# A selective-state recurrence laid out as 8 channels x 16 states on the partitions

### What is the reference?

```python
# DI = 256 channels, 16 states, 16 sequences of 128 tokens
dt = softplus(dt_low @ W_dt.T + b_dt)          # (B, L, DI)
A = -exp(A_log)                                # (DI, 16)
def step(h, inp):
    dt_t, B_t, C_t, x_t = inp
    dA = exp(dt_t[..., None] * A)
    dBx = dt_t[..., None] * B_t[:, None, :] * x_t[..., None]
    h = dA * h + dBx
    y = einsum('bdn,bn->bd', h, C_t)           # sum over the 16 states
    return (h, y)
_, ys = lax.scan(step, h0, xs)
y = ys + xconv * Dp
out = (y * silu(z)) @ W_out.T
```

### What was edited?

The 256 channels x 16 states become 32 units of 8 channels x 16 states, one unit on the 128 partitions, 512 columns wide. For each unit TensorE spreads dt and u = dt * x from the 8 channel rows to the 128 partitions by a float32 matmul each (it reads 32 rows), ScalarE takes the exponential in place in PSUM, VectorE multiplies by B (projected directly in repeated form) and scans with the decay read from PSUM, GpSimd multiplies by C, and TensorE sums over the states into 32 rows of PSUM with a second 0/1 matrix. The sums are issued one unit at a time, four units behind the spreads; the ring of products has four buffers. The three-part bf16 form of B and C and its VectorE steps are gone. The first half of the channels gets its skip and gate inside the loop. The feed-forward's pieces are woven in at other places, with one hidden bank instead of two. The memsets of d_a are gone; the columns where a sequence starts get dt = 0 instead, after u is made, and the exponential leaves these columns at the spread zero.

```diff
+ND, NU, NM, NHC = 3, 2, 3, 4
+Y_LAG = 4
...
+        DREP, UREP = [ps[:, i, :] for i in (6, 0, 1)], [ps[:, i, :] for i in (7, 4)]
...
-            def project_bc(g):
-                w_bc3 = W("w_bc3").rearrange("p (j r) -> p j r", j=HALVES)
+            def project_bc(g, i):
+                w = W("w_c" if i else "w_b").rearrange("p (j r) -> p j r", j=HALVES)
+                if i:
+                    pe.wait_ge(m_bc, g * 2 + 1)
                 for j in range(HALVES):
-                    mm = nc.tensor.matmul(MBC[0:PARTS * 2 * STATE, :], w_bc3[:, j, :], xconv[:, j, :],
-                                          start=(j == 0), stop=(j == HALVES - 1))
+                    mm = nc.tensor.matmul(MBC, w[:, j, :], xconv[:, j, :], start=(j == 0), stop=(j == HALVES - 1))
                 mm.then_inc(m_xdbl, 1)
...
-            def spread_bc(g, n):
-                if n == 0:
-                    pe.wait_ge(m_bc, g + 1)
-                if n >= NBC:
-                    pe.wait_ge(m_dbx, g * STATE + n - NBC + 1)
-                nc.tensor.matmul(MBB[n % NBC], sel[:, n, :], bc[:, :], start=True, stop=True).then_inc(m_bb, 1)
-                if n >= NBC:
-                    pe.wait_ge(m_cs, g * STATE + n - NBC + 1)
-                nc.tensor.matmul(MCB[n % NBC], sel[:, STATE + n, :], bc[:, :], start=True, stop=True).then_inc(m_cb, 1)
+            def spread_unit(g, i):
+                j, b, r = i // (ROWS * GRP), i // GRP % ROWS, i % GRP
+                rows = slice(32 * r, 32 * r + 32)
+                onto = W("spread")[rows, b * 128:(b + 1) * 128]
+                if i % (ROWS * GRP) == 0:
+                    pe.wait_ge(m_dtz, g * 2 + j + 1)
+                if i >= ND:
+                    pe.wait_ge(m_h, g * UNITS + i - ND + 1)
+                nc.tensor.matmul(DREP[i % ND], onto, dt[rows, j, :], start=True, stop=True,
+                                 tile_position=(32 * r, 0)).then_inc(m_drep, 1)
+                if i >= NU:
+                    pe.wait_ge(m_dbx, g * UNITS + i - NU + 1)
+                nc.tensor.matmul(UREP[i % NU], onto, u[rows, j, :], start=True, stop=True,
+                                 tile_position=(32 * r, 0)).then_inc(m_urep, 1)
+            def gather_unit(g, i):
+                j, b, r = i // (ROWS * GRP), i // GRP % ROWS, i % GRP
+                pe.wait_ge(m_hc, g * UNITS + i + 1)
+                nc.tensor.matmul(MY[32 * r:32 * r + 32, j, :], W("gather")[:, b * 32:(b + 1) * 32], hc[i % NHC][:, :],
+                                 start=(b == 0), stop=(b == ROWS - 1), tile_position=(0, 32 * r)).then_inc(m_y, 1)
...
-                def add_y(n):
-                    pe.wait_ge(m_hc, g * SUMS + n + 1)
-                    for j in range(HALVES):
-                        mm = nc.tensor.matmul(MY[:, j, :], ident, hc[n % NM][:, j, :], start=(n == 0), stop=(n == SUMS - 1))
-                    mm.then_inc(m_y, 1)
-                first = NBC
-                if before is None:
-                    for n in range(NBC):
-                        spread_bc(g, n)
-                else:
+                first = 0
+                if before is not None:
                     first = len(SPREAD)
                     pe.wait_ge(xT_ready[4], before * SG + SG)
-                for n in range(SUMS + Y_LAG):
-                    if first <= n + NBC < STATE:
-                        spread_bc(g, n + NBC)
-                    if n >= Y_LAG:
-                        add_y(n - Y_LAG)
+                for i in range(first, UNITS):
+                    spread_unit(g, i)
+                    if i >= Y_LAG:
+                        gather_unit(g, i - Y_LAG)
                     if before is not None:
                         for f in range(FFN_TILES):
-                            if F_HIDDEN[f] == n:
+                            if F_HIDDEN[f] == i:
                                 ffn_hidden(before, f)
-                        if n == F_OUT:
+                        if i == F_OUT:
                             ffn_out(before)
-                    if n == FIRST_KV:
-                        if before is None:
-                            pe.wait_ge(rest_in, 16)
-                        keys_and_values("x0", g, 0).then_inc(kv0, 1)
+                if before is None:
+                    pe.wait_ge(rest_in, 16)
+                pe.wait_ge(m_h, g * UNITS + UNITS)
+                keys_and_values("x0", g, 0).then_inc(kv0, 1)
+                for i in range(UNITS - Y_LAG, UNITS):
+                    gather_unit(g, i)
...
-            def decay_and_c(g, n):
-                if n == 0:
-                    act.wait_ge(m_dt, g * 2 + 2)
-                if n >= NM:
-                    act.wait_ge(m_h, g * STATE + n - NM + 1)
-                dt_s = dt[:, :, :].rearrange("p j (s t) -> p j s t", s=SG)
-                for j in range(HALVES):
-                    da = nc.scalar.activation(d_a[n % NM][:, j, :, 1:], dt_s[:, j, :, 1:], ACT.Exp,
-                                              scale=neg_a[:, j * STATE + n:j * STATE + n + 1])
-                da.then_inc(m_da, 1)
-                act.wait_ge(m_cb, g * STATE + n + 1)
-                if n >= NM:
-                    act.wait_ge(m_hc, g * SUMS + n - NM + 1)
-                nc.scalar.copy(c_s[n % NM][:, :], MCB[n % NBC]).then_inc(m_cs, 1)
+            def decay(g, i):
+                act.wait_ge(m_drep, g * UNITS + i + 1)
+                d = DREP[i % ND].rearrange("p (s t) -> p s t", s=SG)[:, :, 1:]
+                nc.scalar.activation(d, d, ACT.Exp, scale=neg_a[:, i:i + 1]).then_inc(m_da, 1)
...
-            def part_bc(g, part):
-                if part == 0:
-                    dve.wait_ge(m_bcraw, g + 1)
-                    ins = nc.vector.tensor_copy(bc[:, :], bc_raw[:, :])
-                else:
-                    dve.wait_ge(m_part, g * (len(PART_BC) - 1) + part)
-                    if part == 1:
-                        ins = nc.vector.tensor_tensor(bc_r1[:, :], bc_raw[:, :], bc[:, :], ALU.subtract)
-                    elif part == 2:
-                        link(nc.vector.tensor_copy(bc_mid[:, :], bc_r1[:, :]))
-                        ins = nc.vector.tensor_tensor(bc_r2[:, :], bc_r1[:, :], bc_mid[:, :], ALU.subtract)
-                    else:
-                        nc.vector.tensor_copy(bc[32:64, :], bc_mid[32:64, :])
-                        ins = nc.vector.tensor_copy(bc[64:96, :], bc_r2[64:96, :])
-                ins.then_inc(m_bc if part == len(PART_BC) - 1 else m_part, 1)
...
+                nc.vector.memset(dt[:, j, :].rearrange("p (s t) -> p s t", s=SG)[:, :, 0:1], 0.0).then_inc(m_dtz, 1)
...
-            def d_bx_of(g, n):
-                dve.wait_ge(m_bb, g * STATE + n + 1)
-                b_all = MBB[n % NBC].unsqueeze(1).to_broadcast([128, HALVES, TOK])
-                if n == 0:
-                    dve.wait_ge(m_u, g * 2 + 2)
-                if n >= NM:
-                    dve.wait_ge(m_h, g * STATE + n - NM + 1)
-                nc.vector.tensor_tensor(d_bx[n % NM][:, :, :], u[:, :, :], b_all, ALU.mult).then_inc(m_dbx, 1)
-            def scan(g, n):
-                dve.wait_ge(m_dbx, g * STATE + n + 1)
-                dve.wait_ge(m_da, g * STATE + n + 1)
-                if n >= NM:
-                    dve.wait_ge(m_hc, g * SUMS + n - NM + 1)
-                nc.vector.tensor_tensor_scan(h[n % NM][:, :, :].rearrange("p j t -> p (j t)"),
-                                             d_a[n % NM][:, :, :, :].rearrange("p j s t -> p (j s t)"),
-                                             d_bx[n % NM][:, :, :].rearrange("p j t -> p (j t)"),
+                dve.wait_ge(m_u, g * 2 + j + 1)
+                nc.vector.memset(dt[:, j, :].rearrange("p (s t) -> p s t", s=SG)[:, :, 0:1], 0.0).then_inc(m_dtz, 1)
+            def d_bx_of(g, i):
+                dve.wait_ge(m_urep, g * UNITS + i + 1)
+                if i == 0:
+                    dve.wait_ge(m_bc, g * 2 + 1)
+                if i >= NM:
+                    dve.wait_ge(m_h, g * UNITS + i - NM + 1)
+                nc.vector.tensor_tensor(d_bx[i % NM][:, :], UREP[i % NU], b_rep[:, :], ALU.mult).then_inc(m_dbx, 1)
+            def scan(g, i):
+                dve.wait_ge(m_dbx, g * UNITS + i + 1)
+                dve.wait_ge(m_da, g * UNITS + i + 1)
+                if i >= NM:
+                    dve.wait_ge(m_hc, g * UNITS + i - NM + 1)
+                nc.vector.tensor_tensor_scan(h[i % NM][:, :], DREP[i % ND], d_bx[i % NM][:, :],
                                              0.0, ALU.mult, ALU.add).then_inc(m_h, 1)
+            def gated(g, j, t):
+                link(nc.vector.scalar_tensor_tensor(yz[:, j, t], xconv[:, j, t], W("d_skip")[:, j:j + 1], MY[:, j, t],
+                                                    op0=ALU.mult, op1=ALU.add))
+                nc.vector.tensor_tensor(yz[:, j, t], yz[:, j, t], silu_z[:, j, t], ALU.mult).then_inc(m_yz, 1)
...
-                for n in range(first, STATE):
-                    if n + 1 < STATE:
```

(82 more changed lines are left out.)

93 lines of the change are left out of this document (41 added, 52 removed).

### What does the profiler show before the change?

The page is one execution under the profiler, slowest core; times in us unless marked ns, Lnnn a source line. Parts: engine busy times, 40 slices in busy tenths (PEclk is TensorE's granted clock), DMA queues, the critical chain, the costliest instruction groups (busy, mean ns, idle before and its releaser), DMA issues.

```text
span 1076.3 us, 15410 instructions
## 1 busy us (share of the span) xinstructions
PE 843.8 (78%) x4448; PEld 451.1 (42%) x4448; DVE 814.6 (76%) x1586; ACT 548.7 (51%) x2246; POOL 370.2 (34%) x201
## 2 busy tenths in 40 slices
PE   5566699799677479979967549979987657987994
PEld 2122365466323245546522225455642214554662
DVE  1999584588899947468999966556889995756783
ACT  3542274388653045548854207536875412823782
POOL 2355222243144421334234333124414542233420
PEclk9788699799888669989989858997998875987997
DMA  6000000000000000000000000000000000000000
GB/s 225 0 1 0 10 2 1 1 1 6 1 1 0 20 12 2 1 1 2 6 0 1 10 22 1 2 1 1 1 6 0 1 10 1 1 1 1 2 2 10
DMA packets 2824, 9.83 MB, mean 9 GB/s; under 512 B 336, under 2 KB 720, under 8 KB 2512
## 3 DMA queue, kind: packets, MB, share of 16 engines
q1 hardware_dynamic: 2736, 8.78, 2.5%
HBM read 7.73 MB, written 1.05 MB: 8 GB/s over the span
## 4 chain that ended last, share of the span: by engine, by line
PE 45%; DVE 25%; issue 22%; ACT 4%; POOL 2%; DVEq 0%; ACTq 0%; POOLq 0%
PE ps L477 12%; DVE h L968 8%; PE ps L488 6%; PE ps L501 4%; PE ps L569 3%; DVE d_bx L960 2%; PE ps L606 2%; PE ps L334 2%; PE ps L406 2%; DVE prob_T L1040 2%; PE ps L403 2%; PE ps L460 2%; ACT prob L765 2%; PE ps L444 1%; PE ps L405 1%
## 5 line engine op out<-in xcount | busy, mean ns | idle before, releaser
L765 ACT ACTIVATE prob<-ps,n_max 128x120 f32<-128x120 f32 (+1 forms) x768 | 268.2, 385 | 29.2 <-DVE n_max L1032 29.2
L1233 POOL TENSOR_TENSOR k_exp<-k_T,const_w 128x960 f32<-128x960 f32 (+1 forms) x92 | 173.5, 1905 | 277.5 <-ACT k_T L721 201.7
L1221 POOL TENSOR_TENSOR hc<-h,c_s 128x1024 f32<-128x1024 f32 x60 | 148.3, 2472 | 246.9 <-DVE h L968 246.9
L477 PE MATMUL ps<-k_exp,q_T 128*128 128x480 f32 (+1 forms) x384 | 213.4, 642 | 15.6 <-ACT q_T L729 8.6
L968 DVE TENSOR_TENSOR_SCAN h<-d_a,d_bx 128x1024 f32<-128x1024 f32 x64 | 212.2, 3320 | 0.0
L1032 DVE TENSOR_REDUCE n_max<-ps 128x4 f32<-128x480 f32 (+1 forms) x192 | 127.7, 665 | 102.0 <-PE ps L477 100.3
L412 PE MATMUL ps<-hc,const_w 128*128 128x512 f32 x240 | 152.1, 767 | 59.6 <-POOL hc L1221 59.1
L765 ACT ACTIVATION_READ_ACCUMULATOR prob<-ps,n_max 128x1 f32 x768 | 176.2, 229 | 0.0
L488 PEld LDWEIGHTS ps<-const_w,prob 128*120 128x120 f32 (+1 forms) x768 | 90.7, 141 | 115.2 <-ACT prob L765 65.0
L1040 DVE COPY prob_T<-ps 120x512 f32<-120x512 f32 (+1 forms) x192 | 130.6, 680 | 10.5 <-PE ps L501 5.1
L488 PE MATMUL ps<-const_w,prob 128*120 128x128 f32 (+1 forms) x768 | 121.4, 282 | 6.5 <-ACT prob L765 5.3
(11 more groups left out here) (140 smaller groups left out, 1141.3 us busy)
## 6 DMA issues: line engine op xcount, KB each, us to landing
rest_w<-rest_w_dram SPq DMA_DIRECT2D x1, 2888.0 KB, 14.9
x_pad<-x_pad_dram SPq DMA_DIRECT2D x4, 262.0 KB, 2.7
x<-x_tok_dram SPq DMA_DIRECT2D x4, 256.0 KB, 2.7
out_dram<-x SPq DMA_DIRECT2D x4, 256.0 KB, 2.1
sel<-sel_dram SPq DMA_DIRECT2D x1, 768.0 KB, 8.3
mamba_w<-mamba_w_dram SPq DMA_DIRECT2D x1, 691.0 KB, 4.1
u<-conv_rep_dram SPq DMA_DIRECT2D x1, 512.0 KB, 5.2
ctx_T<-ctx_T_dram SPq DMA_DIRECT2D x4, 120.0 KB, 2.6
```

What stands on the lines that cost most here:

```text
L477: nc.tensor.matmul(S[k % NS][:, 0:HQ * keys], q_T[:, s * LEN:(s + 1) * LEN], k_exp[s % 2][:, q * HQ:(q + 1) * HQ, 0:keys], start=True, sto ...
L765: ex = nc.scalar.activation(prob[k % NP][:, h_, 0:keys], S[k % NS][:, h_ * keys:(h_ + 1) * keys], ACT.Exp, bias=n_max[k % NP][:, h_:h_ + 1 ...
L1221: nc.gpsimd.tensor_tensor(hc[n % NM][:, :, :], h[n % NM][:, :, :], c_s[n % NM][:, :].unsqueeze(1).to_broadcast([128, HALVES, TOK]), ALU.mu ...
L1233: nc.gpsimd.tensor_tensor(*masked_k(s, half, 2, ATTN[a]["keys"]), ALU.mult).then_inc(at[a, "km"], 1)
```

### What were the times without the change?

| what | value |
|---|---|
| median of 3 runs | 1081.92 us (1080.11 to 1085.45) |
| span of the profiled execution | 1076.3 us |
| TensorE matmul busy | 843.8 us (78%) |
| VectorE busy | 814.6 us (76%) |
| ScalarE busy | 548.7 us (51%) |
| GpSimd busy | 370.2 us (34%) |
| chain that ended last | TensorE 45%, VectorE 25%, issue 22%, ScalarE 4% |
| scan, 64 times | 212.2 us |
| d_bx, 64 times | 76.2 us |
| GpSimd's hc, 60 times | 148.3 us |
| sum over the states on TensorE (L412), 240 times | 152.1 us |

### What was predicted before the run?

The prediction took TensorE to bound the recurrence, at 85 us a group against 75 before, plus some 5 us of woven feed-forward; less savings, net 9 us a group, 36 in all, giving 1118 us, between 1090 and 1160.

### Faster or slower?

Change in run time: +25.9%.

The kernel takes 1360.97 us (median of 4 runs, 1357.0 to 1366.61), against 1081.01 us before: 1.259 times as long, 95% interval 1.255 to 1.263. The profiled execution spans 1364.8 us, 288.5 us more than the one before. Ratios and intervals go by a kernel's fast runs; of the kernel with spreads and gathers both over 128, one of the four runs, the profiled one of 1154.23 us, was slow and is left out of its ratio.

A forecast was written before the change was run, and what follows sets the result against it.

The forecast's parts named there:

- busy without a gap, I expect nearly full clock: TensorE in the recurrence: working without idle gaps, it was expected near full clock, above the 0.86 it had with gaps.
- 2.57 us a unit, 2.65 with seams: TensorE's time for a unit's three float32 matmuls, estimated at 0.86 us each without overlap; 85 us a group.
- TensorE becomes the limit either way: Recurrence: TensorE's 85 us a group would exceed VectorE's 59 us, or 78 us if the scan stayed slowed.
- I expect the scan to escape the contention: VectorE's scan, decay from PSUM: free of SBUF contention with GpSimd, read as 1.4 us; about 1.85 us a unit with product.
- Given back per group: Savings: about 3.5 us from VectorE's tail, including the last h times c, and perhaps 1 us from part_bc leaving VectorE.
- The sum: Whole kernel: 10 to 15 us more per group, less savings, plus 1 us for wider projections; net 9 us, 36 in all.
- Spread and gather cross in the array, so I expect no overlap: TensorE in each unit: two spreads and one gather would run one after another, 2.57 us together.
- the forecast's way to be faster: Recurrence: seams and crossings overlap or spreads run side by side, VectorE's 59 us decides, near 1035 us; chance of faster 0.12.

### Why was the prediction wrong?

The forecast was 1118 us, between 1090 and 1160, slower with a chance of 0.83. The direction and the engine that became the limit were right, the size was not: +280 us instead of +37.

- **The step that failed: "busy without a gap, I expect nearly full clock."** This is the main cause of the measured time. In the changed kernel TensorE was busy for 89.85 us of the 90 between 38 and 128 us at a granted clock of 0.50, the level of 1.2 GHz, and a unit (two spreads, which bring dt and u from 32 rows onto 128 partitions, and one gather, which sums over the states) took 5.55 us. In the stretch where the clock was 1.00 the same unit took 2.89 us. With only the spreads of dt and u widened from 32 to 128 rows (zero weights in the rest, the same 512 columns) the clock was 1.00 from 38 us on and the kernel took 1162.12 us: 199 of the 280 us. The trace before could not show this, as its recurrence had no 32-row matmuls; it did show 0.86 with idle gaps, and the inference from gaps to clock was mine.
- **What in the stream does it: the order is shown, the rule is not.** Ten extra matmuls that read 128 rows, put right behind gathers in the first recurrence, lifted the clock there to 1.00, and the kernel took 1308.73 us; the same ten between the two spreads of a unit left it at 0.50 and gave 1383.28 us. Their width made no difference: ten extras of 32 columns gave 1309.18 us. With 128-column gathers one by one the clock was 0.50 and the kernel took 1394.71 us, with the same gathers in pairs up to 1.00 and 1199.16 us, but part of that gain is not the clock's, as spreads of neighbouring units then ran side by side. Full-row matmuls that ran side by side did not lift the clock: four gathers at once, 1.94 us together, left it at 0.50. Whether few rows alone or also the row-tiled form of the spreads keeps the clock down stays open; with spreads of 64 rows (1317.34 us) the same stream took 136.0 us in the second recurrence and 108.2 us in the third, at different clocks.
- **A page that says otherwise.** The page "TensorE: Matmul & The Clock Gate" of the Trainium skill, in its section "Part 1: The HAM clock gate (the "warmup" mystery)", has activity release the throttle, with 2.4 GHz under sustained work. By that rule the clock would have been full in the recurrence. The measurement decides: sustained work of this kind ran at 1.2 GHz for some 160 us.
- **"2.57 us a unit, 2.65 with seams": too small.** At full clock it is 2.89 us. With all matmuls at 128 x 128 it is 2.57 us, as estimated, so mixing tiles of 32 x 128 or 128 x 128 with tiles of 128 x 32 costs 0.32 us a unit, which the forecast put at 0.08. In the whole kernel: 1162.12 us with spreads of 128 x 128 and gathers of 128 x 32, 1136.76 us with all at 128 x 128.
- **"TensorE becomes the limit either way": right.** With the clock and the mixed tile shapes both taken out the kernel takes 1136.76 us, inside the range, and still 1.049 (1.042 to 1.056) times the kernel before. Three float32 matmuls a unit outlast VectorE's 1.9 us.
- **"I expect the scan to escape the contention": right, on few instances.** A scan of 1024 columns took 3.62 us before while GpSimd's product ran, and 2258 ns at the shortest. With the decay in PSUM a scan of 512 columns takes 1197 to 1218 ns in all 128 instances. Most of them meet no product of GpSimd, which now has time to finish between scans; where one does, the scan is no slower:

```profile
394.80 1.26 POOL L1192 TENSOR_TENSOR hc<-h,c_rep 128x512 f32<-128x512 f32 x1 [4.45 <-DVE h L950]
395.22 1.21 DVE L950 TENSOR_TENSOR_SCAN h<-ps,d_bx 128x512 f32<-128x512 f32 x1
```

VectorE's busy time fell from 814.6 to 727.5 us. The page "SBUF — State Buffer" of the Trainium skill, in its section "SBUF: two separate sides", names the mechanism, a port pair that GpSimd and a VectorE operation with two SBUF inputs hold exclusively. The trace agrees: 3.62 us with both inputs in SBUF under a product, 1.21 us for half the columns with one in PSUM. Nothing came of it, as VectorE was no longer the limit.
- **"Given back per group", some 3.5 us and 1 us: mostly not seen.** The stretches between recurrences are 3.1 us shorter in all, nearly all of it in the third, and the start, with the wider B and C projections, is 5.5 us longer. The sum was also 5 us short by its own terms: 10 us more in the first group and 15 in each of the other three, less 3.5 each, make 41 us and not 36.
- **"Spread and gather cross in the array, so I expect no overlap": right for this order.** In another order tiles do overlap, as the forecast's way to be faster had it ("spreads from different row groups run side by side"): with the gathers issued four at a time they took 1.94 us together, four spreads of neighbouring units took 3.9 us instead of 7.4, and the kernel took 1241.93 us at the slow clock.

### What carries over to other kernels?

Read the granted clock beside TensorE's busy share, stretch by stretch, and don't take one for the other: before moving a recurrence onto matmuls that read 32 rows, look at what the rest of the stream reads, because a full busy row with a clock of 0.5 costs nearly twice its time (5.55 against 2.89 us a unit here). Padding the contraction to 128 rows with zero weights, or issuing full-row matmuls one right behind the other, can be worth more than the work it adds. Count in what mixed tile shapes cost (0.32 us in a unit of three matmuls here), and issue tiles that lie side by side together, since in this kernel four gathers cost what one does. When an order changes both the clock and what overlaps, read the two apart before crediting either.

### What did the runs show of the hardware that was not expected?

- A TensorE busy without a gap stays at the granted clock 0.50 for the whole first recurrence (first scan to last 160.2 us) when two of three matmuls read 32 rows.
- Order alone moves the clock: with the same ten extra matmuls a clock of 0.50 and 1383.28 us, or 1.00 in most of the first recurrence and 1308.73 us.
- Adding ten matmuls behind gathers in the first recurrence made the kernel 52 us faster than the change without them.
- The same stream can run at either clock: with 64-row spreads the second recurrence took 136.0 us and the third 108.2 us.
- Matmuls of 32 rows on different row groups overlap when nothing stands between them: four spreads took 3.8 us at a clock of 0.50, where one by one they take 7.4.
- Gathers of 128 x 32 between matmuls of 128 x 128 cost 0.32 us a unit at full clock: 2.89 against 2.57 us.
